# Beta by copies: the delta-rule layers without turned weighted keys, and the next batch projected at the stage's end

## The chip, the cores and the metric

The kernel runs on one core of one Trainium2 chip. The metric is the device time of one execution in microseconds; a kernel is given by the median of its runs. The core has five engines with an instruction queue each: PE (TensorE, matrix products into the eight PSUM banks), DVE (VectorE), ACT (ScalarE), POOL (GpSimd) and SP (SyncE, which issues transfers here). Each works through its queue in order, and a semaphore holds the head of a queue until another engine has counted it up.

## The reference

An audio tower of two layers for 16 sequences of 254 steps and 128 features. The part that the change touches is `fast_ff`, which runs twice: a layer norm, a projection to q, k, v and beta for 8 heads of 64, and a delta rule along the sequence:

```python
q = jax.nn.softmax(q, axis=-1)
k = jax.nn.softmax(k, axis=-1)
beta = jax.nn.sigmoid(beta)
def step(W, inp):
    qt, kt, vt, bt = inp
    wk = jnp.einsum('bhde,bhe->bhd', W, kt)
    v_new = bt * (vt - wk)
    W = W + jnp.einsum('bhd,bhe->bhde', v_new, kt)
    out = jnp.einsum('bhde,bhe->bhd', W, qt)
    return (W, out)
```

The result goes through `out_w` and is added to the layer's input. All other parts (token mixer, state-space layer, two mixtures of experts, feed-forward) are as they were.

## The kernel before

The program is a row of phases with a barrier behind each. Two of them are `fast_weights(k, layer, ...)`, L1543: layer 0 and layer 1 of the delta rule. Everything below happens in it, and all its instructions are written out by Python loops, so that the order of the source is the order of each engine's queue.

A sequence (a batch `b`) is cut into two chunks of 127 steps (`u` = 0, 1). Within a chunk the recurrence is solved as a triangular system: with A the products of keys with keys, the inverse of a unit triangular matrix is applied to the values. The inverse of the 32x32 diagonal blocks is made on VectorE, all blocks of a batch in 128 lanes at once, in 62 dependent *half-steps* (`go_on`, L2175 to L2191: a product L2189, then an addition L2182); larger blocks are put together by small products on PE.

A *stage* is one round of the software pipeline, and does three things at a time: it **prepares** batch b, **inverts** batch b-1 and **substitutes** (solves) batch b-2. With 16 batches there are 18 stages, of which 14 do all three.

- *Prepare.* PE projects q, k and beta (`project`, L1758). VectorE takes the maximum (L2113) and subtracts it (L2122), ScalarE takes the exponential (L2007), VectorE sums (L2128) and inverts the sums (L2134). Beta is an exponential on ScalarE (L2058) and two small operations on VectorE (L2203, L2210). `scale_kb` (L2140) multiplies beta with the inverse sum, and GpSimd makes both the weighted keys kb (L1723) and the keys (L1725), then the queries (L1729). PE turns kb, k and q (`turn`, L1787), ScalarE copies them out (`turned`, L2012). PE forms kb times k (`sum_a`, L1802) and kb times q (`sum_qk`, L1818); ScalarE copies the first out in one piece of 1024 columns a chunk (`copy_a`, L2018), VectorE masks the second (`mask_qk`, L2162), four operations a stage.
- *Invert.* SyncE sends A through device memory into lanes and the inverted blocks back; VectorE turns them (`turn_blocks`, L2156).
- *Substitute.* PE makes the off-diagonal blocks (`below_blocks` L1833, `corner_blocks` L1849, with ScalarE's copies L2064 and L2039). Then for each chunk: `solve_first` (L1863), ScalarE's copy into `u_new` (`solved`, L2033), `join_rest` (L1876), VectorE's addition into the right-hand side (`rest`, L2147), `solve_second` (L1888), `solved` again. After chunk 0 PE forms the state (`next_state`, L1900, with kb), ScalarE copies it twice (L2082), PE carries it into chunk 1 (`carry`, L1911) and ScalarE copies the values (`copy_v`, L2027). The outputs are `first_outputs` (L1926) and `second_outputs` (L1939 and L1946); ScalarE copies them out (`outputs`, L2047) and PE projects them (`project_out`, L1956).

The order around the change stands in the calls at the end of each engine's `stage`. On VectorE it is a list of pieces of the half-step chain, with the other operations between them; a half-step that follows its predecessor directly waits for its result:

```python
go_on(16, 24)
rest(0)
go_on(24, 28)
...
go_on(29, 46)
rest(1)
go_on(46, 57)
mask_qk(0, 0)
```

Of the kernel before, what the change touches and what calls it, by code (L numbers as in the profile page):

```python
# [29 lines left out]
C = L // 2  # L30
# [1512 lines left out]
def fast_weights(k, layer, weights, loaded, n_loaded):  # L1543
# [29 lines left out]
    with ExitStack() as ctx:  # L1573
# [3 lines left out]
        def sem(name):  # L1577
# [12 lines left out]
        beta = sb("beta", [C, LANES, NH, 1])  # L1590
        kb_scale = per("kb_scale", [C, NH, 1])
        kb_first = [sb(f"kb_first{n}", [128, NH, D]) for n in range(3)]
        kb_last = sb("kb_last", [128, NH, D])
        kb_t = per("kb_t", [128, NP, 128])
# [4 lines left out]
        k_rows = per("k_rows", [128, NH, D])  # L1599
# [5 lines left out]
        qk = both("qk", [128, 2, NP, 128])  # L1605
# [6 lines left out]
        u_new = per("u_new", [128, NH, D])  # L1612
        state = sb("state", [128, NP, 2, D])
# [15 lines left out]
        TURN_K, TURN_KB, TURN_Q = (7, 3), (6, 7), (3, 6)  # L1629
# [7 lines left out]
            "beta_exp", "beta_one", "beta", "kb", "rhs", "turn_k", "turn_q", "turn_kb", "k_t", "q_t",  # L1637
            "kb_t", "a_sum", "a_t", "qk_sum", "qk_even", "qk_odd",
            "a_out", "a_in", "unit", "kb_scale", "x_out", "x_in",
# [64 lines left out]
        def _(pool):  # L1704
            for u in chunks:
                for t in (k_rows[u], q_rows[u], rhs[u]):
                    pool.memset(t[:, :, :], 0.0)  # L1707
            for t in (*kb_first, kb_last):
                pool.memset(t[:, :, :], 0.0)
            pool.memset(state[:, :, :, :], 0.0)  # L1710
# [5 lines left out]
            def stage(b, par, prepares, inverts, substitutes):  # L1716
                if not prepares:
                    return
                c = b * 2
                for u in chunks:  # L1720
                    pool.wait_ge(s["kb_scale"], c + u + 1)
                    kb = kb_last if u else kb_first[b % 3]
                    pool.tensor_tensor(kb[0:C], k_rows[u][0:C], wide(kb_scale[u][:, :, :]), ALU.mult)\  # L1723
                        .then_inc(s["kb"], 1)
                    pool.tensor_tensor(k_rows[u][0:C], k_rows[u][0:C], wide(total["k"][u][:, :, :]),  # L1725
                                       ALU.mult).then_inc(s["rows_k"], 1)
                for u in chunks:
# [10 lines left out]
        def _(pe):  # L1738
# [10 lines left out]
            def stage(b, par, prepares, inverts, substitutes):  # L1749
# [8 lines left out]
                def project(name, u, bk, free, count):  # L1758

                    if not prepares:  # L1760
                        return
# [3 lines left out]
                              chunk_of(b, u), w[:, at:at + n], start=True, stop=True).then_inc(s["proj_" + name], 1)  # L1765
# [24 lines left out]
                def sum_a(u):  # L1790
# [708 lines left out]
```

## Time and profile before

| | |
|---|---|
| median of 3 runs | 2832.88 us (2831.8 to 2836.68) |
| the profiled execution | 2837.27 us, its span 2835.2 us, mean granted clock 0.896 |
| busy in the span | PE 2336.6 us (82%), DVE 1906.0 (67%), ACT 1225.4 (43%), POOL 649.4 (23%) |
| layer 0 of the delta rule, first to last `below_blocks` | 1353.1 to 1862.6 us, 16 starts |
| layer 1 of the delta rule, the same | 2057.9 to 2569.0 us, 16 starts |

The busy shares of the whole span mix phases with different limits; only the two delta-rule layers are touched. Durations below are of the profiled execution, whose time is 4.4 us above the median. PE's groups are pipelined: in the timeline a group's duration runs to its last result, and the next group can start some 0.1 us earlier. An fp32 product counts as two records on PE.

### The profile page before, as it was taken

The page shows a single profiled execution, that of the slowest core. Times are in us where ns is not written, and L with a number is a line of the kernel's source. Part 1 is how long each engine was busy: PE and PEld are TensorE (multiplying, and loading weights), DVE is VectorE, ACT ScalarE, POOL GpSimd, SP SyncE. Part 2 cuts the span into 40 slices and gives each one's busy share as a digit, 9 for nine tenths or more (in the row PEclk, how much of TensorE's full clock was granted, in tenths as well). Part 3 has the DMA queues.
Part 4 walks back from the last instruction along what each step waited for, and adds up shares of the span by engine and source line. Part 5 has one row for each costly group of instructions (what it writes and reads, how often), then busy time and mean ns, then how long its engine had stood idle before and what let it go on. Part 6 is the DMA issues. An engine that isn't in the chain of part 4 may idle for free. (4 is left out here: it accounts for less than half of the span.)

```text
span 2835.2 us, 42760 instructions
## 1 busy us (share of the span) xinstructions
PE 2336.6 (82%) x15946; PEld 1380.6 (49%) x15946; DVE 1906.0 (67%) x4350; ACT 1225.4 (43%) x2009; POOL 649.4 (23%) x612
## 2 busy tenths in 40 slices
PE   6757878777777999995989999879598999986698
PEld 2232333333233444433667777654377777764443
DVE  2346777777846777766888888713689888872332
ACT  4555555555543222243444444335244444433332
POOL 0004777777730000002122211100222121210000
PEclk9878999999888999997999889889799889988699
DMA  1000000000010000001232222210122222221000
GB/s 36 0 10 1 0 1 0 0 1 0 1 45 0 0 1 0 0 28 24 49 53 46 46 46 46 46 27 0 28 49 50 46 46 46 46 46 29 0 0 30
DMA packets 280814, 65.81 MB, mean 23 GB/s; under 512 B 272969, under 2 KB 274466, under 8 KB 280226
## 3 DMA queue, kind: packets, MB, share of 16 engines
q1 hardware_dynamic: 280610, 63.09, 11.2%
q8 instruction: 128, 2.10, 0.3%
q14 instruction: 76, 0.62, 0.1%
HBM read 44.20 MB, written 18.86 MB: 22 GB/s over the span
## 5 line engine op out<-in xcount | busy, mean ns | idle before, releaser
L999 POOL TENSOR_TENSOR ma_hc<-ma_state,ma_c 128x508 f32<-128x508 f32 x256 | 297.3, 1189 | 176.7 <-DVE ma_state L1099 117.6
L2182 DVE TENSOR_TENSOR fw_lane_x<-fw_lane_x,fw_lane_p 128x126 f32<-128x126 f32 (+22 forms) x992 | 299.0, 301 | 25.7
L2189 DVE TENSOR_TENSOR fw_lane_p<-fw_lane_a,fw_lane_x 128x126 f32<-128x126 f32 (+22 forms) x992 | 272.3, 274 | 33.0 <-DMA fw_lane_a<-fw_a_dram 7.5
L1099 DVE TENSOR_TENSOR_SCAN ma_state<-ma_da,ma_ps_dbx 128x510 f32<-128x510 f32 x176 | 204.0, 1201 | 81.6 <-issue 80.8
L847 PE MATMUL ma_ps_y<-ma_hc,const 128*128 128x508 f32 x480 | 229.4, 604 | 0.0
L1204 ACT ACTIVATE ex_sig<-ex_gate,ex_gate_scaled 128x508 f32<-128x508 f32 x128 | 87.5, 683 | 271.4 <-PE ex_gate L1174 271.4
L1764 PE MATMUL fw_p<-fw_w,xn 128*127 128x512 f32 (+1 forms) x384 | 143.0, 518 | 30.5 <-POOL fw_x_t L1711 21.0
L2033 ACT ACTIVATE fw_u_new<-fw_p 64x512 f32<-64x512 f32 x128 | 75.6, 591 | 213.9 <-PE fw_p L1888 176.5
L1707 POOL MEMSET fw_k_rows<- 128x512 f32 x4 | 2.1, 525 | 665.0 <-POOLq L81 665.0
L1723 POOL TENSOR_TENSOR fw_kb_first<-fw_k_rows,fw_kb_scale 127x512 f32<-127x512 f32 x32 | 33.4, 1043 | 499.4 <-DVE fw_kb_scale L2140 499.4
L847 PEld LDWEIGHTS ma_ps_y<-ma_hc,const 128*128 128x128 f32 x480 | 93.4, 197 | 102.2 <-issue 87.6
L1165 PE MATMUL ex_total<-ex_weighted,ex_down 128*128 128x508 f32 x256 | 130.7, 592 | 10.8 <-DVE ex_weighted L1229 10.8
L1218 DVE SCALAR_TENSOR_TENSOR ex_gelu<-ex_gate,ex_bias,ex_sig 128x508 f32<-128x508 f32 x128 | 95.6, 747 | 63.6 <-ACT ex_sig L1204 63.6
L1174 PE MATMUL ex_gate<-xn,ex_gate_up 128*128 128x508 f32 x256 | 131.8, 596 | 5.1 <-PEq L81 5.1
L1178 PE MATMUL ex_up<-xn,ex_gate_up 128*128 128x508 f32 x256 | 130.8, 593 | 0.0
L1729 POOL TENSOR_TENSOR fw_q_rows<-fw_q_rows,fw_total_q 127x512 f32<-127x512 f32 x64 | 66.8, 1044 | 257.6 <-DVE fw_total_q L2134 257.4
L965 ACT ACTIVATE ma_da<-ma_dt,ma_a 128x508 f32<-128x508 f32 x176 | 115.2, 708 | 6.8 <-DVE ma_dt L1049 6.7
L1086 DVE TENSOR_TENSOR ma_ps_dbx<-ma_ps_b,ma_dtx 128x508 f32<-128x508 f32 x176 | 112.0, 683 | 6.0 <-PE ma_ps_b L821 5.3
L2007 ACT ACTIVATE fw_k_rows<-fw_k_rows 127x512 f32<-127x512 f32 x64 | 40.3, 630 | 172.4 <-DVE fw_k_rows L2122 172.4
L2064 ACT ACTIVATE fw_below<-fw_p 32x512 f32<-32x512 f32 x64 | 37.6, 588 | 176.2 <-PE fw_p L1833 175.9
L826 PE MATMUL ma_ps_c<-ma_bc,select 128*128 128x508 bf16 x128 | 52.8, 413 | 73.2 <-ACT ma_c L948 45.7
L2147 DVE TENSOR_TENSOR fw_rhs<-fw_rhs,fw_p 64x512 f32<-64x512 f32 x64 | 44.3, 692 | 100.0 <-PE fw_p L1876 99.9
(319 smaller groups left out, 5212.6 us busy)
## 6 DMA issues: line engine op xcount, KB each, us to landing
fw_lane_a<-fw_a_dram SPq DMA_DIRECT2D x64, 256.0 KB, 3.8
fw_a_dram<-fw_a_t SPq DMA_DIRECT2D x128, 64.0 KB, 1.9
fw_x_dram<-fw_lane_x SPq DMA_DIRECT2D x64, 128.0 KB, 2.9
fw_x_rows<-fw_x_dram SPq DMA_DIRECT2D x128, 64.0 KB, 2.2
fw_x_t<-fw_x_dram SPq DMA_DIRECT2D x128, 64.0 KB, 2.2
x_in<-in_x SPq DMA_DIRECT2D x4, 512.0 KB
ex_gate_up<-in_gate_up SPq DMA_DIRECT2D x1, 2048.0 KB
out<-h SPq DMA_DIRECT2D x1, 2032.0 KB, 6.2
```

Source lines behind the costliest of these rows:

```text
L847: pe.matmul(y_sum[h][:, 0:W2], k.ident, hc[(2 * n + h) % 8][:, :], start=False, stop=n == DS - 1).then_inc(s["y_add"], 2 if n - 1 in PAIRE ...
L965: act.activation(dst[:, :, 1:L + 1], two(dt[u][h][:, :]), ACT.Exp, scale=a[:, h, n:n + 1]).then_inc(s["da"], 1)
L999: pool.tensor_tensor(two(hc[m % 8][:, :]), state[m % 4][:, :, 1:L + 1], two(c_kept[n % 4][:, :]), ALU.mult).then_inc(s["hc"], 1)
L1086: dve.tensor_tensor(dbx[h][:, :, 1:L + 1], two(b_all[:, 0:W2]), two(dtx[u][h][:, :]), ALU.mult).then_inc(s["dbx"], 1)
L1099: dve.tensor_tensor_scan(line(state[m % 4][:, :, :]), line(decay), line(driven), 0.0, ALU.mult, ALU.add).then_inc(s["scan"], 1)
L1165: pe.matmul(total[:, 0:W2], down[:, e, j, :], weighted[n % 2][:, :], start=False, stop=n == NHF - 1).then_inc(s["downed"], 1)
L1174: pe.matmul(gate[j][:, 0:W2], gate_up[:, e, j * H:(j + 1) * H], x, start=True, stop=True).then_inc(s["gated"], 1)
L1178: pe.matmul(up[j][:, 0:W2], gate_up[:, e, I0 + j * H:I0 + (j + 1) * H], x, start=True, stop=True).then_inc(s["upped"], 1)
L1218: dve.scalar_tensor_tensor(gelu[j][:, :], gate[j][:, 0:W2], bias[:, e, j:j + 1], sig[j][:, :], ALU.add, ALU.mult).then_inc(s["gelu"], 1)
L1764: pe.matmul(bank[0:C, bk, u * NH:u * NH + n] if name == "beta" else bank[0:C, bk, 0:n], chunk_of(b, u), w[:, at:at + n], start=True, stop= ...
L2182: dve.tensor_tensor(below, below, p, ALU.add).then_inc(inverted[j], 1)
L2189: dve.tensor_tensor(p, lane_a[1 - par][:, j:j + 1, j + 1:BLOCK].to_broadcast(shape), lane_x[1 - par][:, 0:shape[1], j:j + 1].to_broadcast( ...
```

## The change

Beta no longer sits in turned keys. The kernel keeps minus beta (`less_beta`), one number for each step and head:

- A and the query products are formed from the plain keys on both sides, so that kb, its scale (`scale_kb`), its two turns on PE and their two copies go away.
- `copy_a` applies minus beta as ScalarE's scale, which is one number for each partition; since it differs from head to head, a chunk takes eight copies of 128 columns instead of one of 1024.
- GpSimd multiplies the solution `u_new` by minus beta into `weighted` (a new product for each chunk, behind `solved(u, 1)`). `next_state`, `first_outputs` and `second_outputs` take `weighted` and the plain keys or query products; `outputs` copies with scale -1.
- GpSimd's copy of the unit lanes is ScalarE's `start_lanes`.
- PE: the projections of batch b+1 for q, k and beta stand at the end of stage b; the state's part of the second outputs is a function of its own, ahead of the chunk's; turns, `sum_a` and `sum_qk` are in other places.
- ScalarE: exponentials and turned copies of the next batch stand ahead of the copies of the below and corner blocks.
- VectorE: the first two half-steps of batch b (`begin`) are done at the end of stage b; `rest`, `mask_qk` and the softmax operations stand at other half-steps.

```diff
-                turn("kb", 0, kb_first[b % 3], TURN_KB[0], "kb", "beta_exp", b + 1)
...
-                        act.activation(a_t[b % 3][:, u].rearrange("j r p i -> j r (p i)"),
-                                       bank[:, SUM_A[u]:SUM_A[u] + 2, :], ACT.Copy).then_inc(s["a_t"], 1)
+                        for h in range(start, stop):
+                            p, r = divmod(h, 2)
+                            ins = act.activation(a_t[b % 3][:, u, r, p, :], bank[:, SUM_A[u] + r, p * 128:(p + 1) * 128],
+                                                 ACT.Copy, scale=less_beta[b % 3][:, u, h, :])
...
+                for u in chunks if substitutes else ():
+                    pool.wait_ge(s["beta"], b - 1)
+                    pool.wait_ge(s["first"], c - 3 + u)
+                    pool.wait_ge(s["second"], c - 3 + u)
+                    pool.wait_ge(s["out_sum"], c - 4)
+                    pool.tensor_tensor(weighted[u][0:C], u_new[u][0:C], wide(less_beta[(b - 2) % 3][0:C, u]), ALU.mult)\
+                        .then_inc(s["weighted"], 1)
...
-                    pe.wait_ge(s["second"], upto[0])
+                    pe.wait_ge(s["weighted"], upto[0])
...
+                def start_lanes():
+                    if prepares:
+                        act.wait_ge(s["x_out"], max(b - 1, 0) * 32)
+                        act.activation(lane_x[par][:, :, :].rearrange("p c i -> p (c i)"), unit, ACT.Copy)\
+                            .then_inc(s["unit"], 1)
...
-                go_on(16, 24)
+                go_on(9, 30)
                 rest(0)
...
+                go_on(30, 44)
+                mask_qk(0, 0)
+                go_on(44, 45)
+                mask_qk(0, 1)
+                go_on(45, 56)
+                mask_qk(1, 0)
+                go_on(56, 57)
+                mask_qk(1, 1)
+                go_on(57, 58)
                 rest(1)
-                go_on(46, 57)
-                mask_qk(0, 0)
-                go_on(57, 58)
-                mask_qk(0, 1)
                 go_on(58, 2 * BLOCK - 2)
-                mask_qk(1, 0)
-                mask_qk(1, 1)
+                begin(0, 2)
```

Line numbers of the changed kernel differ: L2166 is its `rest`, L2184 its `mask_qk`, L2205 and L2212 its half-steps, L1804 `sum_a`, L1819 `sum_qk`, L1788 `turn`, L1765 `project`, L1940 and L1954 the second outputs, L2039 `copy_a`, L2026 the exponentials, L2056 `solved`, L2070 `outputs`, L2082 beta's exponential, L2108 the state copies.

**On VectorE**, from the masks to the first maximum of the next stage, as it was (L2162 the masks, L2113 the maximum, L2122 the subtraction):

```order
L2162 TENSOR_TENSOR fw_qk_0<-fw_p,fw_masks 128x512
L2182 TENSOR_TENSOR fw_lane_x<-fw_lane_x,fw_lane_p 128x15x3
L2162 TENSOR_TENSOR fw_qk_0<-fw_p,fw_masks 128x512
L2189 TENSOR_TENSOR fw_lane_p<-fw_lane_a,fw_lane_x 128x30
L2182 TENSOR_TENSOR fw_lane_x<-fw_lane_x,fw_lane_p 128x15x2
L2189 TENSOR_TENSOR fw_lane_p<-fw_lane_a,fw_lane_x 128x16
L2182 TENSOR_TENSOR fw_lane_x<-fw_lane_x,fw_lane_p 128x16
L2162 TENSOR_TENSOR fw_qk_1<-fw_p,fw_masks 128x512 x2
L2113 TENSOR_REDUCE fw_top_k<-fw_p 127x8
L2189 TENSOR_TENSOR fw_lane_p<-fw_lane_a,fw_lane_x 128x31
L2122 TENSOR_TENSOR fw_k_rows<-fw_p,fw_top_k 127x512
```

and as it is now:

```order
L2184 TENSOR_TENSOR fw_qk_last<-fw_p,fw_masks 128x512
L2212 TENSOR_TENSOR fw_lane_p<-fw_lane_a,fw_lane_x 128x45
L2184 TENSOR_TENSOR fw_qk_last<-fw_p,fw_masks 128x512
L2205 TENSOR_TENSOR fw_lane_x<-fw_lane_x,fw_lane_p 128x15x3
L2166 TENSOR_TENSOR fw_rhs<-fw_rhs,fw_p 64x512
L2212 TENSOR_TENSOR fw_lane_p<-fw_lane_a,fw_lane_x 128x30
L2205 TENSOR_TENSOR fw_lane_x<-fw_lane_x,fw_lane_p 128x15x2
L2212 TENSOR_TENSOR fw_lane_p<-fw_lane_a,fw_lane_x 128x16
L2205 TENSOR_TENSOR fw_lane_x<-fw_lane_x,fw_lane_p 128x16
L2212 TENSOR_TENSOR fw_lane_p<-fw_lane_a,fw_lane_x 128x31
L2205 TENSOR_TENSOR fw_lane_x<-fw_lane_x,fw_lane_p 128x31
L2138 TENSOR_REDUCE fw_top_k<-fw_p 127x8
```

The second `rest` (L2166), which stood behind half-step 45, has come behind all four masks, with four half-steps left; the two rows of 128x31 are the next batch's first.

**On PE**, from `solve_second` of chunk 0 (the first L1888) to the state's part of the second outputs (L1939, now L1940), as it was:

```order
L1888 MATMUL fw_p<-fw_rhs,fw_x_t 64x64 x8
L1775 MATMUL fw_p<-fw_w,xn 127x512
L1900 MATMUL fw_p<-fw_u_new,fw_kb_first 64x64 x8
L1926 MATMUL fw_p<-fw_qk_0,fw_u_new 64x128 x8
L1911 MATMUL fw_p<-fw_state,fw_k_t_last 127x128 x4
L1787 MATMUL fw_p<-const,fw_q_rows 128x128 x4
L1863 MATMUL fw_p<-fw_rhs,fw_x_t 64x64 x8
L1787 MATMUL fw_p<-const,fw_q_rows 128x128 x4
L1876 MATMUL fw_p<-fw_u_new,fw_a_t 64x64 x8
L1818 MATMUL fw_p<-fw_q_t_first,fw_kb_t 128x128 x8
L1888 MATMUL fw_p<-fw_rhs,fw_x_t 64x64 x8
L1939 MATMUL fw_p<-fw_q_t_last,fw_state 128x128 x4
```

and as it is now:

```order
L1888 MATMUL fw_p<-fw_rhs,fw_x_t 64x64 x8
L1776 MATMUL fw_p<-fw_w,xn 127x512
L1900 MATMUL fw_p<-fw_weighted,fw_k_first 64x64 x8
L1928 MATMUL fw_p<-fw_qk_first,fw_weighted 64x128 x8
L1911 MATMUL fw_p<-fw_state,fw_k_t_last 127x128 x4
L1819 MATMUL fw_p<-fw_q_t_first,fw_k_t_first 128x128 x8
L1863 MATMUL fw_p<-fw_rhs,fw_x_t 64x64 x8
L1819 MATMUL fw_p<-fw_q_t_last,fw_k_t_last 128x128 x8
L1876 MATMUL fw_p<-fw_u_new,fw_a_t 64x64 x8
L1765 MATMUL fw_p<-fw_w,xn 127x512
L1888 MATMUL fw_p<-fw_rhs,fw_x_t 64x64 x8
L1940 MATMUL fw_p<-fw_q_t_last,fw_state 128x128 x4
```

`sum_qk` of chunk 0 (L1819) has moved up behind `carry` (L1911), and a projection of the next batch (L1765) has come between `join_rest` (L1876) and `solve_second` of chunk 1.

**On ScalarE**, from the second `solved` of chunk 0 to the exponentials of the next batch, as it is now:

```order
L2056 ACTIVATE fw_u_new<-fw_p 64x512
L2039 ACTIVATE fw_a_t<-fw_p,fw_less_beta 128x128 x8
L2108 ACTIVATE fw_state<-fw_p 64x4x64 x2
L2070 ACTIVATE fw_out_t<-fw_p 128x4x127
L2050 ACTIVATE fw_rhs<-fw_p 127x512
L2056 ACTIVATE fw_u_new<-fw_p 64x512
L2020 ACTIVATE fw_lane_x<-fw_masks 128x512
L2056 ACTIVATE fw_u_new<-fw_p 64x512
L2070 ACTIVATE fw_out_t<-fw_p 128x4x127
L2026 ACTIVATE fw_k_first<-fw_k_first 127x512
L2082 ACTIVATE fw_less_beta<-fw_p 127x16
L2026 ACTIVATE fw_k_last<-fw_k_last 127x512
```

The eight copies of A (L2039) stand between `solved` and the state copies, where one copy of 1024 columns (L2018) stood; the exponentials of the next batch (L2026) stand, as before, behind the second copy of the outputs (L2070).

## Rows read from the trace of the kernel before

**Rows 1.** Windows of layer 0, 14 rounds and four: us, busy (records) by engine, PE clock

```profile
1353.10:1828.10 475.00, 432.94 (x5586) 343.70 (x5587) 412.32 (x1250) 216.57 (x375) 93.08 (x96) 0.92 0.27 48
...
1555.50:1691.50 136.00, 126.95 (x1600) 100.86 (x1601) 118.87 (x361) 62.37 (x108) 27.18 (x28) 0.90 0.27 48
```

**Rows 2.** Waits of VectorE, 1555.5 to 1691.5: us in total, times, longest

```profile
DVE fw_rhs L2147 <- PE fw_p L1876: 6.1, 8, 1.2
...
DVE fw_x_turned L2156 <- DMA fw_x_rows<-fw_x_dram: 4.5, 4, 1.4
```

**Rows 3.** Timeline of PE in one round: start, duration, line, names, records

```profile
1588.23 0.63 PE L1787 MATMUL fw_p<-const,fw_kb_first 128*128 128x128 f32 x4 [0.67 <-POOL fw_kb_first L1723]
...
1603.00 0.69 PE L1900 MATMUL fw_p<-fw_u_new,fw_kb_first 128*64 128x64 f32 x16
...
1604.66 1.12 PE L1911 MATMUL fw_p<-fw_state,fw_k_t_last 128*127 128x128 f32 x8
...
1609.49 1.16 PE L1818 MATMUL fw_p<-fw_q_t_first,fw_kb_t 64*128 64x128 f32 x16
1610.58 1.15 PE L1888 MATMUL fw_p<-fw_rhs,fw_x_t 128*64 128x64 f32 x16
1611.66 1.16 PE L1939 MATMUL fw_p<-fw_q_t_last,fw_state 128*128 128x128 f32 x8
1612.74 1.09 PE L1946 MATMUL fw_p<-fw_qk,fw_u_new 128*64 128x128 f32 x16
...
1614.86 4.14 PE L1764 MATMUL fw_p<-fw_w,xn 128*127 128x512 f32 x12
```

**Rows 4.** Timeline of VectorE in the same round

```profile
1590.96 0.17 DVE L2140 TENSOR_TENSOR fw_kb_scale<-fw_total_k,fw_beta 127x8 f32<-127x8 f32 x1
...
1595.90 1.02 DVE L2182 TENSOR_TENSOR fw_lane_x<-fw_lane_x,fw_lane_p 128x115 f32<-128x115 f32 x1
...
1603.06 1.01 DVE L2189 TENSOR_TENSOR fw_lane_p<-fw_lane_a,fw_lane_x 128x128 f32<-128x128 f32 x1
...
1608.28 0.27 DVE L2182 TENSOR_TENSOR fw_lane_x<-fw_lane_x,fw_lane_p 128x110 f32<-128x110 f32 x1
...
1613.30 0.69 DVE L2162 TENSOR_TENSOR fw_qk<-fw_p,fw_masks 128x512 f32<-128x512 f32 x1
...
1616.58 0.68 DVE L2113 TENSOR_REDUCE fw_top_k<-fw_p 127x8 f32<-127x512 f32 x1
...
1619.42 0.17 DVE L2203 TENSOR_SCALAR fw_beta<-fw_beta 127x16 f32<-127x16 f32 x1
```

**Rows 5.** Timeline of ScalarE in the same round

```profile
1592.86 0.60 ACT L2027 ACTIVATE fw_rhs<-fw_p 127x512 f32<-127x512 f32 x1
1593.35 0.59 ACT L2012 ACTIVATE fw_kb_t<-fw_p 128x512 f32<-128x512 f32 x1
...
1603.73 0.78 ACT L2082 ACTIVATE fw_state<-fw_p 64x256 f32<-64x256 f32 x2
...
1611.76 0.59 ACT L2033 ACTIVATE fw_u_new<-fw_p 64x512 f32<-64x512 f32 x1 [2.87 <-PE fw_p L1888]
...
1618.02 0.63 ACT L2007 ACTIVATE fw_k_rows<-fw_k_rows 127x512 f32<-127x512 f32 x1 [3.53 <-DVE fw_k_rows L2122]
1618.55 0.16 ACT L2058 ACTIVATE fw_beta<-fw_p 127x16 f32<-127x16 f32 x1
```

**Rows 6.** Timeline of GpSimd in the same round

```profile
1587.04 1.04 POOL L1723 TENSOR_TENSOR fw_kb_first<-fw_k_rows,fw_kb_scale 127x512 f32<-127x512 f32 x1 [16.52 <-DVE fw_kb_scale L2140]
```

**Rows 7.** Line L965 by itself, in another phase: ns min/median/max

```profile
L965 ACT ACTIVATE ma_da<-ma_dt,ma_a x176: 702/707/724, 245.9 to 794.3; 128x508 f32<-128x508 f32 x176
```

**Rows 8.** Timeline of PE at the end of layer 0

```profile
1884.91 1.94 PE L1888 MATMUL fw_p<-fw_rhs,fw_x_t 128*64 128x64 f32 x16 [0.88 <-DVE fw_rhs L2147]
1886.78 2.08 PE L1939 MATMUL fw_p<-fw_q_t_last,fw_state 128*128 128x128 f32 x8
1888.79 1.98 PE L1946 MATMUL fw_p<-fw_qk,fw_u_new 128*64 128x128 f32 x16
```

More of the change, by code:

```diff
@@ L1589, in fast_weights @@
         q_rows = per("q_rows", [128, NH, D])
[L1590 to L1594, printed above, removed]
+        less_beta = [sb(f"less_beta{n}", [128, LANES, NH, 1]) for n in range(3)]
         lane_a = [sb(f"lane_a{n}", [2 * LANES_OF, BLOCK, BLOCK]) for n in range(2)]
@@ L1597, in fast_weights @@
         lane_p = [sb(f"lane_p{n}", [2 * LANES_OF, BLOCK * BLOCK // 7]) for n in range(2)]
-        k_rows = per("k_rows", [128, NH, D])
+        k_first = [sb(f"k_first{n}", [128, NH, D]) for n in range(3)]
+        k_last = sb("k_last", [128, NH, D])
         k_t_first = sb("k_t_first", [128, NP, 128])
@@ L1604, in fast_weights @@
         q_t_last = [sb(f"q_t_last{n}", [128, NP, 128]) for n in range(3)]
-        qk = both("qk", [128, 2, NP, 128])
+        qk_first = [sb(f"qk_first{n}", [128, 2, NP, 128]) for n in range(2)]
+        qk_last = [sb(f"qk_last{n}", [128, 2, NP, 128]) for n in range(3)]
         a_t = [sb(f"a_t{n}", [128, LANES, 2, NP, 128]) for n in range(3)]
@@ L1612, in fast_weights @@
         u_new = per("u_new", [128, NH, D])
+        weighted = per("weighted", [128, NH, D])
         state = sb("state", [128, NP, 2, D])
@@ L1756, in stage, with project @@
                     work_out(pe, batches, batches_before, x_ready, outputs_before, *upto)
-                def project(name, u, bk, free, count):
-                    if not prepares:
+                def project(name, u, bk, free, count, t=b):
+                    if t >= B:
                         return
@@ L1925, in first_outputs, with state_outputs @@
                         p, r = divmod(h, 2)
-                        mm = pe.matmul(bank[half(r), OUT, p * 128:(p + 1) * 128], u_new[0][:, h, :],
-                                       qk[par][0][:, r, p, :], start=True, stop=True)
+                        mm = pe.matmul(bank[half(r), OUT, p * 128:(p + 1) * 128], weighted[0][:, h, :],
+                                       qk_first[par][:, r, p, :], start=True, stop=True)
                     if stop == NH:
                         mm.then_inc(s["out_sum"], 1)
+                def state_outputs():
+                    if not substitutes:
+                        return
+                    settle()
+                    pe.wait_ge(s["out_t"], upto[0])
+                    for p in range(NP):
+                        pe.matmul(bank[:, OUT, p * 128:(p + 1) * 128], state[:, p, :, :], q_t_last[(b - 2) % 3][:, p, :],
+                                  start=p == 0, stop=False, skip_group_check=True)
                 def second_outputs():
@@ L2103, in stage @@
                 bank_of = {"k": PROJ_K, "q": PROJ_Q}
[L2104 removed]
+                rows = {"k": (k_first[b % 3], k_last), "q": q_rows}
                 upto = (c - 3, c - 2)
@@ L2171, in add_outputs, with steps @@
                         dve.tensor_tensor(r_at, bank[:, PROJECT, 0:L], r_at, ALU.add).then_inc(s["added"], 1)
[L2173 to L2175 removed]
+                def steps(batch, start, stop):
+                    lanes = batch % 2
+                    for half_step in range(start, stop):
                         j, adds = divmod(half_step, 2)
                         shape = [2 * LANES_OF, j // 2 + 1, BLOCK - 1 - j]
[L2178 to L2179 removed]
+                        below = lane_x[lanes][:, 0:shape[1], j + 1:BLOCK]
+                        p = lane_p[lanes][:, 0:shape[1] * shape[2]].rearrange("p (c i) -> p c i", c=shape[1])
                         if adds:
[L2181 removed]
+                            dve.wait_ge(product[j], batch + 1)
                             dve.tensor_tensor(below, below, p, ALU.add).then_inc(inverted[j], 1)
@@ L2191, in go_on @@
+                            dve.wait_ge(s["unit"], batch + 1)
+                        else:
+                            dve.wait_ge(inverted[j - 1], batch + 1)
+                        dve.tensor_tensor(p, lane_a[lanes][:, j:j + 1, j + 1:BLOCK].to_broadcast(shape),
+                                          lane_x[lanes][:, 0:shape[1], j:j + 1].to_broadcast(shape), ALU.mult)\
                             .then_inc(product[j], 1)
+                def go_on(start, stop):
+                    if inverts:
+                        steps(b - 1, start, stop)
```

232 lines of the change are left out of this document (108 added, 124 removed).

## The prediction

> **What bounds the kernel now.** I read three views in this order. The windows place the change: each of the two delta-rule layers has a steady part of 14 rounds (one batch is prepared, the one before inverted, the one before that solved), and the first layer's takes 475.0 us, 33.9 a round [rows 1]. In four of these rounds, 136 us, PE is busy 127 us and VectorE 119, so both are near their limit, and ScalarE (62) and GpSimd (27) are not. PE's granted clock is 0.90 there, so it spends about a fifth of a round at 1.2 GHz.
>
> Busy shares do not tell which of the two sets the round, so the waits come next. VectorE stands idle for something outside it at two places only: its additions to the right-hand side (`rest`, L2147) wait 6.1 us for PE in those four rounds, and the transpose of the inverted blocks (L2156) 4.5 us for its transfer [rows 2]. That is 10.6 / 4 = 2.65 us a round. All else on VectorE follows back to back: its half-steps depend on each other. **VectorE's own round is therefore 33.95 - 2.65 = 31.3 us**, and this is the floor under any new order. PE alone would come to less, because its idle time and its half-clock time are both in its 34. The timelines come last; they give the price of each link.
>
> **What goes, comes and moves, per round.**
> PE loses two turns of weighted keys, 0.63 us each at full clock, and the 0.67 us it waited for GpSimd's product ahead of the first [rows 3]. PE is not the floor, so this is worth nothing by itself; it only lets PE reach its next wait earlier. VectorE loses two `scale_kb` (0.17 each, about 0.09 net since neighbours overlap) and gains three more places where a half-step follows directly on the one it depends on (18 pieces of the chain before, 15 now; some 0.1 each): together +0.1. GpSimd's two products of weighted keys become two products of the solution, 1.04 each as before [rows 6], and its copy moves to ScalarE (0.6). GpSimd's work stretches half-steps: the two at 1595.90 and 1603.06 take 1.02 and 1.01 where their like take 0.27 [rows 4]. In both orders four GpSimd operations of a round meet half-steps, so I count no difference.
>
> The two waits of VectorE go. The transpose now stands behind the six softmax operations, and `rest` is asked for later than PE delivers it: the first after half-step 29 instead of 23, the second after 57 instead of 45. So 2.65 us are offered. **Two other waits take their place**, because a link that VectorE waits for now starts from a VectorE instruction that was moved behind.
>
> Chain A, from the first `rest` to the first mask. `sum_qk(0)` stood behind `join_rest(1)`, and the mask at half-step 57; now the mask is at half-step 44 and `sum_qk(0)` directly behind `carry`. From the end of `rest(0)`: hand-over to PE 0.15 (as from GpSimd's end at 1588.08 to PE's 1588.23), `solve_second` 1.15, hand-over 0.06, copy 0.59, 0.1, the new GpSimd product 1.04, 0.15, `next_state` 0.69, 0.06, the two state copies 0.78, 0.15, `carry` 1.12, `sum_qk` 1.16 less 0.16 of overlap, 0.06 [rows 3, 5, 6]. The sum is 7.1 us. VectorE has 14 half-steps (30 to 43) to do meanwhile; the same 14 now run from 1603.06 to 1608.55 [rows 4], 5.5 us with two GpSimd operations in the way, and 5.2 with one. VectorE waits 1.9 us.
>
> Chain B, from the second `rest` to beta. ScalarE's exponentials of the next batch stand behind `outputs(1)` on its queue, so the earlier projections do not help them. From the end of `rest(1)`: 0.15, `solve_second(1)` 1.08 to the next start, `state_outputs` 1.08, one wide and two narrow projections 1.3 (twelve records, that is four wide and two narrow ones, take 4.14), `second_outputs` 1.09, 0.06, the output copy 0.60, exponential 0.63, beta's exponential 0.16 [rows 3, 5]: 6.1 us. VectorE has the last four half-steps and the two it begins with (some 1.25) and then the stretch from the first maximum to beta, 1616.58 to 1619.42 = 2.84 now [rows 4]: 4.1, and 0.6 more where the second GpSimd product meets a half-step, which is in the 31.3 already. It waits 6.1 - 4.1 - 0.6 = 1.4 us.
>
> `copy_a` becomes sixteen copies of 128 columns with a scale from memory. No row shows one. A copy of 16 columns takes 0.16, of 256 0.39, of 512 0.60; 128 gives 0.27, and a scale from memory adds 0.08 (0.71 against 0.63 for the exponentials of some 508 columns). Full-height copies start 0.11 before the one ahead ends (1592.86 and 1593.35), others do not [rows 5, 7]. So one takes between 0.24 and 0.37; I take 0.28, since these are full-height. Eight of them, 2.2 us, lie between `solved(0,1)` and the state copies of chain A, beside GpSimd and `next_state`, which take 2.0 to 2.1 there: +0.1, or +0.9 at 0.37. The Trainium skill, "ScalarE: Activation LUTs", rules for kernel authors, budgets about 0.3 us for an activation and 0.83 ns for each element. By that a copy would take 0.41, as an estimate from that page, the eight 3.3 and the round 1.2 more; the row of 16 columns, 0.16 whole, speaks against so much.
>
> PE's clock. Ahead of `solve_second(1)` PE has `solve_first(1)`, `sum_qk(1)`, `join_rest(1)` and one projection, some 4.2 us, while VectorE needs from the first mask to `rest(1)` about 6.8 (four masks of 0.69 [rows 4], twelve half-steps, the addition): PE stands 2.6 us, and 2.2 us ahead of `solve_second(0)`. The end of the first layer shows what follows such idling: behind a wait of 0.88 the same three groups run at half clock, 1.94, 2.08 and 1.98 against 1.15, 1.16 and 1.09 [rows 8, 3]. If all of PE's part of chain B ran so, it would cost 2.6 for these and 1.3 for the projections, 3.9; if none, nothing, and not less, because the half clock that PE has now falls where it will have 2.2 us to spare. I take 1.5, under the middle, as the fall comes somewhere inside the chain.
>
> Sum of a round: 31.3 + 0.1 + 1.9 + 1.4 + 0.1 + 1.5 = **36.3 to 36.4, against 33.9**. Thirteen of the 14 rounds pay 2.5, +32 us a layer. In the rounds that drain, twelve half-steps come off the path behind `rest(1)` (-3.3) and one GpSimd product comes on (+1.2): -2. So +30 a layer, +61 in both. On the profiled execution's 2837.3 us that gives 2898; the median of the runs stood 4.4 lower, so **2894 us**.
>
> **Rivals.** *VectorE's floor is reached (faster).* The offered 2.65 is kept, if chains A and B fit behind their cover: round 31.5, (2.4 x 13 + 2) x 2 = 66 less, 2767. It turns on whether A is under 5.2 and B under 4.7; every link of both has its row, and one GpSimd product more stands in A. Partly so (A and B half a microsecond shorter each, no clock loss) it is 33.9 a round, no change.
> *The clock costs nothing.* PE's half clock stays where it has time to spare: round 34.8, +0.9 x 13 - 2 = +10 a layer, 2853. [...] Against it: PE's idle time a round grows from 9 / 4 = 2.3 us [rows 1] to over 7.
> *Small copies at 0.37 or more, and half clock in chain A too* (its PE part is 4.1 us at full clock): round 36.4 + 0.8 + 1.0 = 38.2, +54 a layer, 2941. The Trainium skill's budget of an activation leans this way.
> *The projections ahead free the front of the round*, as VectorE finds the keys' logits ready when it wants their maximum. It does find the first chunk's ready, but the exponentials keep the rest behind `outputs(1)`; this is in B, and no case of its own.
>
> **How the numbers follow.** My forecast has 0.57; the clock free 0.13; dearer copies 0.11; no change 0.07; faster 0.12. About 0.2% (6 us) is what a measurement can tell here. The range runs from inside the no-change case, 2825, to the dearer copies, 2940; it leaves out the faster case and a tail above. Slower 0.81, same 0.07, faster 0.12.
>
> **What would show it.** In the changed profile VectorE's list of waits should have `fw_qk_first` for PE's `sum_qk` (some 2 us a round) and the small beta operation for ScalarE (over 1 us); L2166 and the transpose should have nearly left it. PE should wait for `rest` twice, 2 us and more each, and once about 1 us for `fw_weighted`. Its granted clock should fall below 0.90. The round should be 36 us or more. It is wrong if the mask does not wait, if the round is under 34, or if the 128-column copies take over 0.4.

## The result, and the profile after

The changed kernel takes 2893.07 us (median of 4 runs, 2890.12 to 2908.54) against 2834.39 (2831.80 to 2836.68) for the kernel before: ratio 1.0212, 95% interval 1.0186 to 1.0237. It is slower by 59 us; the forecast was 2894.

The windows of layer 0, which answer to [rows 1]: thirteen rounds, four rounds, and two neighbours of these four. Busy times stand for PE, PE's weight loads, VectorE, ScalarE, GpSimd, then PE's granted clock. PE runs at 2.4 or 1.2 GHz, called full and half clock here; a value between 1.00 and 0.50 says how a stretch divides between the two.

```profile
1352.70:1823.00 470.30, 390.94 (x5099) 305.12 (x5100) 389.01 (x1144) 223.01 (x521) 81.78 (x78) 0.94 0.25 45
1570.80:1714.30 143.50, 118.38 (x1569) 92.30 (x1569) 119.84 (x353) 68.67 (x161) 25.17 (x24) 0.95 0.25 46
1570.80:1607.80 37.00, 31.06 (x393) 24.17 (x392) 30.01 (x89) 17.15 (x40) 6.29 (x6) 0.91 0.25 44
1607.80:1642.60 34.80, 28.18 (x396) 22.03 (x395) 29.92 (x89) 17.22 (x41) 6.29 (x6) 1.00 0.25 47
```

A round takes 470.3 / 13 = 36.2 us on average, and there are two kinds. By the starts of `below_blocks` five of the thirteen take 34.72 each, the others 36.4 to 37.9. In a short one PE's granted clock is 1.00. PE is less busy (118.4 in four rounds, 127.0 before) and has the higher clock (0.95, before 0.90), and yet the rounds are longer.

The kernel before has both kinds too, which the forecast did not tell apart. Here is a round of layer 0 at full clock, and the round of [rows 3]:

```profile
1421.20:1454.00 32.80, 29.29 (x400) 22.80 (x400) 29.68 (x91) 15.27 (x27) 6.80 (x7) 1.00 0.27 49
1589.60:1623.40 33.80, 31.72 (x402) 25.19 (x403) 29.67 (x91) 15.57 (x27) 6.79 (x7) 0.90 0.26 47
```

In the second, the three turns between `below_blocks` and the first `join_rest` take 1.06 to 1.11 us each, against 0.63 to 0.66 in the first, and VectorE waits for the first `rest`, as it does not in the first:

```profile
1430.52 0.69 DVE L2147 TENSOR_TENSOR fw_rhs<-fw_rhs,fw_p 64x512 f32<-64x512 f32 x1
...
1599.89 0.69 DVE L2147 TENSOR_TENSOR fw_rhs<-fw_rhs,fw_p 64x512 f32<-64x512 f32 x1 [1.06 <-PE fw_p L1876]
```

So a round at full clock went from 32.8 to 34.7 us. By these rounds the half clock made the average round of layer 0 longer by 1.1 us before (33.9) and makes it longer by 1.5 now.

The waits of VectorE in the same four rounds, which answer to [rows 2], and then PE's:

```profile
DVE fw_qk_first L2184 <- PE fw_p L1819: 9.5, 4, 2.7
DVE fw_less_beta L2235 <- ACT fw_less_beta L2082: 4.2, 4, 1.1
DVE fw_top_k L2138 <- PE fw_p L1765: 2.8, 2, 1.4
```

```profile
PE fw_p L1888 <- DVE fw_rhs L2166: 17.2, 8, 2.4
PE fw_p L1900 <- POOL fw_weighted L1733: 3.2, 4, 1.0
```

The waits for `rest` and for the inverted blocks are gone; the first mask waits 2.4 a round and beta 1.05. PE waits 2.15 for each `rest`, and 0.8 a round for the new product.

PE's timeline shows where the half clock falls. The first six rows are of the longer round, three from the stretch of chain A and three from that of chain B; the last six are the same groups in the short one. They answer to [rows 3].

```profile
1582.19 1.55 PE L1776 MATMUL fw_p<-fw_w,xn 128*127 128x512 f32 x2
1584.34 1.12 PE L1900 MATMUL fw_p<-fw_weighted,fw_k_first 128*64 128x64 f32 x16 [0.59 <-POOL fw_weighted L1733]
1585.22 1.52 PE L1928 MATMUL fw_p<-fw_qk_first,fw_weighted 128*64 128x128 f32 x16
...
1595.64 1.31 PE L1888 MATMUL fw_p<-fw_rhs,fw_x_t 128*64 128x64 f32 x16 [2.44 <-DVE fw_rhs L2166]
1596.89 2.08 PE L1940 MATMUL fw_p<-fw_q_t_last,fw_state 128*128 128x128 f32 x8
1598.76 1.89 PE L1765 MATMUL fw_p<-fw_w,xn 128*127 128x512 f32 x6
...
1619.23 1.12 PE L1776 MATMUL fw_p<-fw_w,xn 128*127 128x512 f32 x2
1621.38 0.69 PE L1900 MATMUL fw_p<-fw_weighted,fw_k_first 128*64 128x64 f32 x16 [1.02 <-POOL fw_weighted L1733]
1621.86 1.07 PE L1928 MATMUL fw_p<-fw_qk_first,fw_weighted 128*64 128x128 f32 x16
...
1631.97 1.12 PE L1888 MATMUL fw_p<-fw_rhs,fw_x_t 128*64 128x64 f32 x16 [2.44 <-DVE fw_rhs L2166]
1633.02 1.16 PE L1940 MATMUL fw_p<-fw_q_t_last,fw_state 128*128 128x128 f32 x8
1634.01 1.36 PE L1765 MATMUL fw_p<-fw_w,xn 128*127 128x512 f32 x6
```

PE stood 2.44 ahead of the second L1888 both times. The first time the clock fell while that group ran (1.31 against 1.12), and L1940 took 2.08, at 1.2 GHz; the second time it took 1.16, at 2.4 GHz. VectorE's rows of these rounds, which answer to [rows 4], say what it cost: the first mask waited 2.73 and 2.02, and the second maximum 1.44 and nothing.

```profile
1588.96 0.69 DVE L2184 TENSOR_TENSOR fw_qk_first<-fw_p,fw_masks 128x512 f32<-128x512 f32 x1 [2.73 <-PE fw_p L1819]
...
1600.35 0.69 DVE L2138 TENSOR_REDUCE fw_top_k<-fw_p 127x8 f32<-127x512 f32 x1 [1.44 <-PE fw_p L1765]
...
1625.29 0.69 DVE L2184 TENSOR_TENSOR fw_qk_first<-fw_p,fw_masks 128x512 f32<-128x512 f32 x1 [2.02 <-PE fw_p L1819]
```

ScalarE and GpSimd in the short round answer to [rows 5, 6]: eight small copies of A, the two state copies behind them, and the new product.

```profile
1619.95 2.18 ACT L2039 ACTIVATE fw_a_t<-fw_p,fw_less_beta 128x128 f32<-128x128 f32 x8
1622.10 0.78 ACT L2108 ACTIVATE fw_state<-fw_p 64x256 f32<-64x256 f32 x2
```

```profile
1620.16 1.07 POOL L1733 TENSOR_TENSOR fw_weighted<-fw_u_new,fw_less_beta 127x512 f32<-127x512 f32 x1 [8.90 <-ACT fw_u_new L2056]
```

At the end of layer 0, the rows that answer to [rows 8]:

```profile
1876.95 1.12 PE L1888 MATMUL fw_p<-fw_rhs,fw_x_t 128*64 128x64 f32 x16 [0.88 <-DVE fw_rhs L2166]
1877.99 1.16 PE L1940 MATMUL fw_p<-fw_q_t_last,fw_state 128*128 128x128 f32 x8
1880.11 1.09 PE L1954 MATMUL fw_p<-fw_qk_last,fw_weighted 128*64 128x128 f32 x16 [0.96 <-POOL fw_weighted L1733]
```

The wait is the same 0.88 as in [rows 8], and the groups run at full clock now.

### The profile page after: what moved, and what is told of

Read it like the earlier page. It is cut to its first block and busy times, and to the rows that moved or that the text cites. A ratio compares the mean times of both kernels' runs of the same rounds, so it can differ in the third digit from the quotient of the medians.

```text
span 2893.6 us, 42696 instructions
## 1 busy us (share of the span) xinstructions
PE 2308.6 (80%) x15690; PEld 1349.3 (47%) x15690; DVE 1909.0 (66%) x4286; ACT 1278.2 (44%) x2425; POOL 633.3 (22%) x586
## 5 line engine op out<-in xcount | busy, mean ns | idle before, releaser
L2212 DVE TENSOR_TENSOR fw_lane_p<-fw_lane_a,fw_lane_x 128x126 f32<-128x126 f32 (+22 forms) x992 | 290.8, 293 | 33.1 <-DMA fw_lane_a<-fw_a_dram 6.6
L2205 DVE TENSOR_TENSOR fw_lane_x<-fw_lane_x,fw_lane_p 128x126 f32<-128x126 f32 (+22 forms) x992 | 285.7, 288 | 28.0 <-DVE fw_lane_p L2212 0.2
L1733 POOL TENSOR_TENSOR fw_weighted<-fw_u_new,fw_less_beta 127x512 f32<-127x512 f32 x64 | 67.5, 1055 | 744.4 <-ACT fw_u_new L2056 744.4
L2056 ACT ACTIVATE fw_u_new<-fw_p 64x512 f32<-64x512 f32 x128 | 75.7, 591 | 323.6 <-PE fw_p L1888 265.5
L1888 PE MATMUL fw_p<-fw_rhs,fw_x_t 128*64 128x64 f32 x1024 | 83.8, 245 | 127.6 <-DVE fw_rhs L2166 127.6
L1765 PE MATMUL fw_p<-fw_w,xn 128*127 128x512 f32 (+1 forms) x384 | 164.7, 556 | 24.6 <-POOL fw_x_t L1712 21.4
L1888 PEld LDWEIGHTS fw_p<-fw_rhs,fw_x_t 128*64 128x64 f32 x1024 | 75.8, 157 | 155.6 <-issue 155.6
L2039 ACT ACTIVATE fw_a_t<-fw_p,fw_less_beta 128x128 f32<-128x128 f32 x512 | 142.8, 381 | 5.3 <-PE fw_p L1804 3.9
L965 ACT ACTIVATE ma_da<-ma_dt,ma_a 128x508 f32<-128x508 f32 x176 | 115.2, 709 | 6.9 <-DVE ma_dt L1049 6.7
L1765 PEld LDWEIGHTS fw_p<-fw_w,xn 128*127 128x127 f32 x384 | 72.8, 227 | 80.1 <-issue 72.7
```

The costliest lines, as they stand in the source:

```text
L965: act.activation(dst[:, :, 1:L + 1], two(dt[u][h][:, :]), ACT.Exp, scale=a[:, h, n:n + 1]).then_inc(s["da"], 1)
L1765: pe.matmul(bank[0:C, bk, u * NH:u * NH + n] if name == "beta" else bank[0:C, bk, 0:n], chunk_of(t, u), w[:, at:at + n], start=True, stop= ...
L1888: mm = pe.matmul(bank[half(1), SOLVE, h * D:(h + 1) * D], x_t[:, u, h % 2, h // 2, half(1)], rhs[u][:, h, :], start=True, stop=True, tile_ ...
L2039: ins = act.activation(a_t[b % 3][:, u, r, p, :], bank[:, SUM_A[u] + r, p * 128:(p + 1) * 128], ACT.Copy, scale=less_beta[b % 3][:, u, h, :])
L2205: dve.tensor_tensor(below, below, p, ALU.add).then_inc(inverted[j], 1)
L2212: dve.tensor_tensor(p, lane_a[lanes][:, j:j + 1, j + 1:BLOCK].to_broadcast(shape), lane_x[lanes][:, 0:shape[1], j:j + 1].to_broadcast(shap ...
```

## The experiments

Each was timed against the kernel before; the ratio to it is what is compared, with 1.0212 for the changed kernel. Moves are given as they stand in the calls of an engine's stage.

**Chain A taken away (e1_chain_a).**

```diff
 ScalarE
+copy_a(1, 0, NH)
 solved(0, 1)
-copy_a(1, 0, NH)
 PE
 project_v(1)
+sum_qk(0)
...
 carry()
-sum_qk(0)
```

> The changed kernel with two moves: ScalarE makes the eight copies of A for chunk 1 ahead of the second copy of the solution of chunk 0 (it stood idle 2.45 us there), and PE forms the query products of chunk 0 right behind the value projection of chunk 1, where it waited 1.02 us for GpSimd's product. Forecast's theory: the first mask no longer waits (2.0 to 2.7 us a round before), VectorE's wait for beta stays at 1.05, PE's idle time falls and with it part of the half clock; a round of 34.2 instead of 36.2, about 2840 us in all. Rival, that the work itself is dearer (sixteen copies with a scale, GpSimd's product) and the order does not matter: 2890. Rival, that only the clock counts: the round keeps at least 35.5, 2875.

2838.59 us, ratio 0.9999 (0.9990 to 1.0009): the 59 us are gone. Two neighbouring rounds of layer 0:

```profile
1392.40:1425.10 32.70, 28.02 (x393) 21.94 (x392) 29.81 (x89) 17.03 (x41) 6.29 (x6) 1.00 0.28 50
1425.10:1459.20 34.10, 29.67 (x393) 22.76 (x392) 29.88 (x89) 17.09 (x41) 6.30 (x6) 0.95 0.26 48
```

In the first, the only round at full clock, the mask does not wait at all, as was expected. In the eleven behind it (34.0 to 34.3) it waits 1.2 to 1.4, no longer for `sum_qk` but for the first outputs (L1928), which read the tile that the mask writes and come later when groups ahead of them run at half clock. PE's second wait for `rest` fell from 2.44 to 0.48, and the second maximum, which waited 10.1 us in these twelve rounds of the changed kernel, waits no more.

**Chain B shortened (e2_chain_b).** `ahead(t)` stands for the two exponentials of the keys of batch t and that of its beta, which were at the front of the stage.

```diff
 ScalarE
-ahead(b)
...
 solved(1, 1)
+ahead(b + 1)
 outputs(1)
```

> The changed kernel with one move: ScalarE takes the exponentials of the next batch's keys and of its beta ahead of the second copy of the outputs instead of behind it. Forecast's theory: VectorE's wait for beta (1.05 a round) goes and nothing takes its place but 0.1 to 0.2 for a projection, the wait of the first mask stays at 2.0 to 2.7; a round at full clock 33.6 instead of 34.7, with the clock 35.5, about 2875 us. Rival, that the exponentials were hidden: 2893, no change. Rival, that the delayed copy of the outputs holds PE's output projection and the next stage: slower than 2893.

2884.28 us, ratio 1.0155 (1.0135 to 1.0175), 16 us less. The wait for beta has left VectorE's list; the short rounds are 33.64, as expected. The long ones remain, at 35.5 to 37.2 in layer 0; in them the second maximum waits 1.5 to 3.1 us for its projection, and the granted clock of rounds two to thirteen is 0.90 (0.94 in the changed kernel).

**Both (e3_both).** The edits of the two above.

> Both moves at once. Forecast's theory: VectorE waits for nothing outside it over 0.3 us, the floor of 31.3 to 31.6 a round at full clock is reached, some 0.5 to 1 more for the clock: 32.2 on average, about 2790 us, faster than the kernel before (2834). If the two waits are one wait in two places, the gain is no more than the larger of the two alone: 2840. If PE is the bound by then, its waits go too and the round stays over 33.5: 2825.

2804.91 us, ratio 0.9883 (0.9866 to 0.9899), faster than before. The short rounds are 31.66, within 0.3 of the forecast's floor, and no wait of VectorE over 0.3 is left in the shortest; rounds of 33 and 34 with a lower clock (0.95 and 0.90) stand among them, and it is 15 us over the expected.

**More work for PE (e4_more_pe_work).**

```diff
-turn("q", 1, ..., max(b - 1, 0))
+turn("q", 1, ..., max(b - 1, 0), 3 if substitutes else 1)
...
-project("k", 0, ..., b + 1)
+project("k", 0, ..., b + 1, 3 if substitutes else 1)
```

> The changed kernel with more work for PE and nothing else: in each stage that solves, the turn of the second query tile ahead of the first solve of the second half is issued three times, and the key projection ahead of the second one three times, each writing the same values to the same place before its signal; 3.3 us more of PE a round, all of it inside PE's two waits for the right-hand side (1.9 and 2.4). Theory that PE's half clock follows from its idling there and costs 1.5 a round: the granted clock rises to about 1.0 in the rounds, each round is 34.7 as the four best already are, about 2860 us. Rival, that the half clock comes from something else: the rounds stay at 34.7 to 38, 2893. Rival, that PE sets the round: 3.3 x 27 = 90 us slower, 2980.

2863.85 us, ratio 1.0090 (1.0073 to 1.0107): more work for PE makes the kernel 1.2% faster than the changed one. By the trace it is 2.5 us a round and not 3.3 (PE is busy 30.7 in a round of 34.7, and 28.2 before the edit). Eleven rounds of layer 0, each of 34.7:

```profile
1428.30:1810.30 382.00, 337.52 (x4445) 259.86 (x4444) 328.42 (x969) 188.48 (x440) 69.15 (x66) 1.00 0.25 47
```

In rounds two to thirteen the average goes from 36.1 to 34.7, the granted clock from 0.94 to 1.00, and PE's waits for `rest` from 51.8 to 21.6 us in all. The half clock is thus what parts the long rounds from the short, and PE's idling ahead of the two solves brings it. The first round of a layer stays long (38.1, clock 0.85).

**An earlier addition (e5_both_rest_early).** The third edit, on top of e3_both:

```diff
-go_on(9, 30)
+go_on(9, 26)
 rest(0)
-go_on(30, 44)
+go_on(26, 44)
```

> Both moves and a third: VectorE adds the first part of the right-hand side after half-step 26 instead of 30. PE has delivered it 1.3 us before VectorE asks for it, so this only shortens PE's idling ahead of the first solve of the second half (2.0 a round). Theory that the rounds with both moves are 31.66 at full clock and that the longer ones among them come from PE's half clock after its idling: the full-clock round stays at 31.6, more rounds have it, about 2790 us against 2805. Rival, that the longer rounds come from something else (transfers, the first outputs): no change, 2805.

2781.04 us, ratio 0.9801 (0.9782 to 0.9820). The short round is 31.64, as it was, but of the thirteen in layer 0 all but the first and two lie within 0.4 of it. The granted clock of rounds two to thirteen is 1.00 (0.96 in e3_both): less idling of PE, less half clock.

**The old order (e6_old_order).** The lists of PE, ScalarE, GpSimd and VectorE as in the kernel before; on VectorE's, for instance:

```diff
-go_on(30, 44)
+go_on(46, 57)
 mask_qk(0, 0)
...
-begin(0, 2)
```

> The changed computation in the order of before: projections of a batch at the front of its own stage, turns, sums, copies and VectorE's list at the places that they had, with the small copies, GpSimd's products of the solution and ScalarE's copy of the unit lanes at the changed kernel's price (the second query turn takes the bank that it had before). Forecast's theory, that the places on VectorE's list are what costs: the masks and beta do not wait as in the changed kernel, but GpSimd's product (1.04) stands on the chain from the first to the second addition: a round of 33.8 at full clock, and 35.2 to 36.5 with the half clock that less PE work brings, 2880. Theory that the new order alone costs and the computation is free: 34.0 or less, 2834 or less.

2859.48 us, ratio 1.0073 (1.0054 to 1.0092), between the two expectations. So the new computation in the old order costs 0.7%, and the new order the other 1.4%. VectorE's waits in four rounds are the old ones in kind and size (6.7 and 3.6 us against [rows 2]):

```profile
DVE fw_rhs L2157 <- PE fw_p L1877: 6.7, 8, 1.1
DVE fw_x_turned L2166 <- DMA fw_x_rows<-fw_x_dram: 3.6, 4, 0.9
```

By the timelines of four rounds GpSimd's work stretches four half-steps a round in both, to 4.0 us in all here and to 3.4 before. That is 0.6 us of the 0.7 to 0.9 by which a round at full clock is longer (33.5 here, in layer 1, against 32.6 to 32.8); how the rest divides is open.

**The copies alone (e7_copies_early).** ScalarE's edit of the first experiment by itself.

> The changed kernel with ScalarE's eight copies of A for chunk 1 ahead of the second copy of the solution of chunk 0, where it idles, and nothing else moved: the copies leave the chain of the first mask whole. Forecast's term for them is 0.1 us a round: a round at full clock of 34.7 as before, 2890 to 2893. Rival, dearer copies (0.8 a round and more): 2870 or less.

2893.49 us, ratio 1.0202 (1.0172 to 1.0232), no change; short rounds 34.71 against 34.72. The copies' place is worth nothing while `sum_qk` stays where it is.

**VectorE's list set anew (e8_all_tuned).** On top of e5_both_rest_early, parts of the new list:

```diff
+beta's two operations, then shift("k", 1)
...
+add_outputs(), go_on(8, 9), sums("q", 0), go_on(9, 10), inverse_sums("q", 0)
+go_on(10, 11), sums("q", 1), go_on(11, 12), inverse_sums("q", 1)
...
+mask_qk(0, 1), go_on(44, 46), mask_qk(0, 0), go_on(46, 56), mask_qk(1, 0)
+go_on(56, 57), rest(1), go_on(57, 62), mask_qk(1, 1)
```

> Both moves, and VectorE's list set anew: beta's two operations ahead of the second subtraction, the query softmax spread over half-steps 8 to 12, the addition of chunk 0 after 26, the masks after 44, 46, 56 and the last one at the end behind the second addition (after 57). Theory: the floor of 31.3 is VectorE's own work with four half-steps stretched by GpSimd (0.7 each); here fewer of GpSimd's products meet a half-step, and PE's second wait is shorter: a round of 30.8 to 31.3, about 2765 us. Rival, that VectorE's own time is fixed: 31.6, 2790 as with the early addition alone.

2758.53 us, ratio 0.9721 (0.9701 to 0.9742), the fastest here. Four rounds take 31.15 each at full clock:

```profile
1575.20:1699.80 124.60, 112.08 (x1569) 88.17 (x1568) 116.64 (x353) 69.07 (x161) 25.30 (x24) 1.00 0.29 52
```

VectorE's own time is thus not fixed. In a round three half-steps are stretched, where it was four, and one of the three little:

```profile
1577.53 0.54 DVE L2213 TENSOR_TENSOR fw_lane_x<-fw_lane_x,fw_lane_p 128x78 f32<-128x78 f32 x1
1578.40 1.02 DVE L2213 TENSOR_TENSOR fw_lane_x<-fw_lane_x,fw_lane_p 128x100 f32<-128x100 f32 x1
...
1587.62 1.01 DVE L2213 TENSOR_TENSOR fw_lane_x<-fw_lane_x,fw_lane_p 128x130 f32<-128x130 f32 x1
```

**One line of VectorE's list (e9_masks_late).**

```diff
-go_on(30, 44)
+go_on(30, 51)
 mask_qk(0, 0)
-go_on(44, 45)
+go_on(51, 52)
 mask_qk(0, 1)
-go_on(45, 56)
+go_on(52, 56)
```

> The changed kernel with one line of VectorE's list: the two masks of chunk 0 after half-steps 51 and 52 instead of 44 and 45, seven more half-steps (some 2.1 us) as cover for the chain from the first addition to the first mask; PE's, ScalarE's and GpSimd's orders as changed. Forecast's theory: the mask's wait (2.0 at full clock) goes, beta's stays, a round of 32.7 at full clock; and since PE then waits less for the second addition, less half clock, 32.7 to 33.5: about 2815 us. Rival, that the chain itself sets the round wherever VectorE asks for it: the wait only moves, to the second addition or the masks of chunk 1, 2893.

2814.72 us, ratio 0.9931 (0.9914 to 0.9947): two masks asked for 2.1 us later take some 79 us off the changed kernel and make it faster than the one before. Rounds are 32.76 to 34.4. The chain is as long as it was; only its cover grew.

**Projections at the front (e10_projections_front).** The six `project` calls of the next batch go to the head of their own stage.

> The changed kernel with the projections of a batch at the front of its own stage on PE, ahead of the value projection, as they were before the change; all else as changed. Theory: on VectorE's new list the maximum of the keys comes right behind the stage's last half-steps, so that the projections at the front lie in the chain from the second addition to beta behind the second outputs, and VectorE waits for the first maximum as well: a round of 37.0 at full clock, 38 to 39 with the half clock, 2950 to 2960 us. The forecast had counted the projections ahead as no case of its own; if that holds, 2893. If they hinder where they stand, faster than 2893.

2977.33 us, ratio 1.0503 (1.0485 to 1.0520): 2.9% more than the changed kernel, some 82 us, at rounds of 38.5 to 39.7 behind the first. In four rounds the maxima of the keys wait 20.9 us for their projections. The projections ahead are worth much to the new list.

**A longer chain (e11_longer_chain).**

```diff
+if u == 0:
+    few = less_beta[(b - 2) % 3][0:C, u, 0:7].to_broadcast([C, 7, D])
+    pool.tensor_tensor(spare[0:C], u_new[u][0:C, 0:7], few, ALU.mult)
 pool.tensor_tensor(weighted[u][0:C], u_new[u][0:C], ...)
```

> The changed kernel with one more product on GpSimd in each stage that solves, of seven of the eight heads (0.9 us) into a spare tile, ahead of the product of the solution of chunk 0. Theory that chain A sets the round, so that GpSimd's product on it is paid in full: the wait of the first mask grows by 0.9 to 1.0, a round of 35.6 to 35.7 at full clock, about 37 with the half clock, 2920 to 2935 us. Rival, that the chain has slack or that the product matters by stretching half-steps alone: 2893 to 2900.

2990.75 us, ratio 1.0563 (1.0538 to 1.0587). It was expected to cost its 0.9 and a little clock; it cost 3.6 us a round in layer 0 and 2.8 in layer 1. No round runs at full clock any more (two neighbours below, 38.5 and 40.0, clock 0.87), and the mask waits 4.4 instead of 2.4 (17.6 in four rounds). The rival is not the cause: half-steps that meet GpSimd's products lose 2.9 us a round by it, where they lost 2.6.

```profile
1672.70:1711.20 38.50, 32.02 (x393) 24.91 (x392) 30.60 (x89) 17.15 (x41) 7.18 (x7) 0.87 0.23 42
1711.20:1751.20 40.00, 32.51 (x394) 25.57 (x392) 30.04 (x89) 17.17 (x41) 7.24 (x7) 0.87 0.23 41
```

**The old computation with a better list (e12_before_rest_late).** The kernel before:

```diff
-go_on(16, 24)
+go_on(16, 26)
 rest(0)
...
-go_on(29, 46)
+go_on(29, 50)
 rest(1)
```

> The kernel before, with two places on VectorE's list moved and nothing else: the addition of chunk 0 after half-step 26 instead of 24, that of chunk 1 after 50 instead of 46, where PE has delivered (it waited 6.1 us in four rounds for them, 1.5 a round). Theory that the places on VectorE's list set the round, with the old computation as with the new: the waits for PE go, a round of 32.5 to 33 instead of 33.9, about 2790 us, so that the new computation in its best order (2758) keeps no more than 30 us of its lead. Rival, that the wait only moves, to the masks or to the transfer of the inverted blocks: 2830 or more, and the whole lead is the new computation's.

2803.48 us, ratio 0.9878 (0.9847 to 0.9909), rounds of 32.3 to 33.8, in which VectorE now waits 0.5 to 0.6 for a mask. Two numbers on the old list gain 1.2%. So of the 2.8% of e8_all_tuned no more than 1.6% is shown to be the new computation's; the old one with a list set anew as thoroughly was not tried.

## Why the prediction was right, and where it was not

- **VectorE's floor** was put at 31.3 + 0.1. Less its two outside waits, the short round is 34.72 - 2.02 - 1.05 = 31.65, and e3_both runs at 31.66. Shown; 0.25 low. It is not "the floor under any new order", though: e8_all_tuned goes to 31.08, as fewer of GpSimd's products meet a half-step.
- **Chain A** was put at 1.9. It measured 2.02 at full clock. That it is this chain is shown from three sides: shortened (e1) or covered (e9), the round at full clock comes to 32.75 and 32.76 without the wait; lengthened (e11), the wait grows.
- **Chain B** was put at 1.4 for beta's wait, measured 1.05. The rest of what chain B costs is the second maximum's 1.44, in rounds at half clock alone; the forecast had booked that under the clock. e2 shows that ScalarE's place for the exponentials was the link.
- **The small copies** were put at 0.28 each between 0.24 and 0.37. The eight take 2.18, so one starts each 0.27, though one lasts 0.38 from start to end. By e7 the term is 0.01 a round where 0.1 was put, and the rival of dearer copies falls. The Trainium skill, "ScalarE: Activation LUTs", rules for kernel authors, gives 0.41 for such a copy, as an estimate from its figures; that is near the 0.38 that one lasts, while eight times that, 3.3, is half more than the 2.18 that eight in a row take here.
- **PE's clock** is the step that failed in its reading, though not in its sum. "If all of PE's part of chain B ran so" and "PE's granted clock should fall below 0.90" expected more half clock than before. There is less: 0.95 in the four rounds against 0.90 [rows 1], and PE idles 25.1 / 4 = 6.3 us a round, not "over 7". What changed is where the half clock falls. Before, it fell ahead of the first `join_rest` and cost 1.1 us a round of layer 0, nearly all in the first addition's wait; now it falls into chains A and B and costs 1.5. Of the 2.3 us that an average round lost, the clock is thus 0.4 and the order 1.9. Nor is it 1.5 in each round: it is nothing in some and 1.7, 2.3 or 3.2 in others (36.4, 37.0 and 37.9 less 34.7). The average is 36.2 - 34.7 = 1.5 in layer 0 and 1.9 in layer 1; without the first round of a layer, which e4 does not shorten, 1.4 and 1.7, and that is what e4 takes away. The 1.5 was a choice between nothing and 3.9, and that it met the average is luck. Nor does one wait tell what follows it: behind 0.88 the groups of [rows 8] ran at half clock before, and behind the same wait they now run at full clock.
- **The draining rounds** were put at -2 a layer; behind the thirteenth round layer 0 gains 3.1, up to the start of layer 1, and layer 1 gains 0.5, up to the end.
- **The sum**: thirteen rounds cost 29.4 us in layer 0 and 33.0 in layer 1, against 32. The terms that were off (floor +0.25, A +0.1, B -0.35) cancel, so that the total's fit to 1 us is in part luck.
- **The rival on the other side** was right in its mechanism: with A and B under their covers the floor is reached, by a handful of moved calls. It needed e1 and e2 together: they are worth 2.1% and 0.6% alone and 3.3% at once. In rounds two to thirteen of layer 0 the average goes from 36.1 to 35.8 by e2 alone, as the half clock takes back most of the 1.1 that it saves at full clock, and from 34.0 to 32.9 by the same edit on top of e1.
- **"No case of its own"**, of the projections ahead, was short-sighted: e10 shows that without them a round is some 3 us longer.

## What to carry to other kernels

When an order is written by hand, write for each link between engines what starts it, how long it takes and what the waiting engine has to do meanwhile; a link that is short of cover by 2 us costs 2 us a round however many instructions the change took away. Look first at the side that asks: asking later for a mask or a sum cost nothing here and was worth as much as shortening the chain. Where the chain runs over PE, idle time ahead of it can be paid for again at half clock: here 0.9 us more on the chain cost about three. And look at rounds at full clock and the others apart, in the kernel before as well, ahead of any forecast of what the clock will cost.

## What the runs showed of the hardware

PE's clock answered to work that computes nothing new: 2.5 us of repeated products a round brought the granted clock of rounds two to thirteen from 0.94 to 1.00 and the kernel from ratio 1.0212 to 1.0090. Rounds with the same instructions and the same wait of 2.44 ran at either level, so that rounds of 34.7 and 37 alternate at the end of layer 0. A half-step of VectorE that meets a product of GpSimd lasted until about 0.1 us after that ended (1.02 instead of 0.24 at 1610.33, with a product from 1610.21 to 1611.25), while a maximum, which reads PSUM, kept its time beside one (0.64 at 1640.66, with a product from 1640.82 to 1641.86). The Trainium skill, "SBUF — State Buffer", two separate sides, names an exclusive lock of the port pair that the two engines share, for VectorE operations with two SBUF operands; the traces agree.
